# Mamba stage of a two-layer network: softplus, the bf16 thirds of B and C, and the first convolution tap move from VectorE to ScalarE and GpSimd

## Time and profile before

| what | value |
|---|---|
| median of three runs | 2367.68 us |
| profiled execution, its own time | 2369.61 us |
| profiled execution, span | 2367.1 us |
| VectorE busy, whole span | 1531.3 us (65%) |
| TensorE busy, whole span | 1923.9 us (81%) |
| ScalarE busy, whole span | 849.5 us (36%) |
| GpSimd busy, whole span | 578.2 us (24%) |
| first scan of the Mamba stage starts at | 203.48 us |

### The profile page before, as it was taken

The page is one execution under the profiler, slowest core; times in us unless marked ns, Lnnn a source line. Parts: engine busy times, 40 slices in busy tenths (PEclk is TensorE's granted clock), DMA queues, the critical chain, the costliest instruction groups (busy, mean ns, idle before and its releaser), DMA issues. The chain is left out here.

```text
span 2367.1 us, 35878 instructions
## 1 busy us (share of the span) xinstructions
PE 1923.9 (81%) x13980; PEld 1187.9 (50%) x13980; DVE 1531.3 (65%) x2744; ACT 849.5 (36%) x1336; POOL 578.2 (24%) x455
## 2 busy tenths in 40 slices
PE   5957767677564998865899999999999999984596
PEld 5732222232222554543576666666666676653475
DVE  3746989999995421123577777777777777774232
ACT  3014534335341211000545455454555545440010
POOL 0004444534541000001123232232323223231101
PEclk9977777788786899877899999999999999996798
DMA  6010000000003799612001101110110111001684
GB/s 188 1 34 0 0 0 0 0 0 0 0 1 160 280 358 342 237 43 57 26 2 41 42 8 35 41 41 2 42 42 1 41 42 36 7 2 42 193 254 129
DMA packets 49098, 163.99 MB, mean 69 GB/s; under 512 B 11670, under 2 KB 28362, under 8 KB 40042
## 3 DMA queue, kind: packets, MB, share of 16 engines
q1 hardware_dynamic: 48170, 160.22, 21.1%
q0 software_dynamic: 768, 1.57, 0.2%
HBM read 152.54 MB, written 8.45 MB: 68 GB/s over the span
## 5 line engine op out<-in xcount | busy, mean ns | idle before, releaser
L1760 PE MATMUL enc_g<-s_enc_h1T,s_enc_w 96*128 96x512 f32 x576 | 262.2, 605 | 16.3 <-ACT s_enc_h1T L1590 16.3
L514 POOL TENSOR_TENSOR s_mam_dbu<-s_mam_dtu,s_mam_b 128x1536 f32<-128x1536 f32 x64 | 221.5, 3464 | 190.2 <-ACT s_mam_b L562 109.9
L815 DVE TENSOR_TENSOR_SCAN s_mam_state<-mam_da,s_mam_dbu 128x512 f32<-128x512 f32 x192 | 220.6, 1204 | 46.5 <-ACT mam_da L602 23.7
L1547 POOL TENSOR_TENSOR s_enc_var<-s_enc_var,s_enc_neg_half 128x2 f32<-128x2 f32 x96 | 67.2, 700 | 744.3 <-DVE s_enc_var L1884 744.3
L704 PE MATMUL mam_y<-s_mam_hc,s_kept_ident 128*128 128x512 f32 x384 | 222.1, 725 | 0.7 <-DVE s_mam_hc L821 0.7
L602 ACT ACTIVATE mam_da<-s_mam_dt,s_mam_decay 128x480 f32<-128x480 f32 x192 | 124.0, 660 | 251.1 <-DVE s_mam_state L815 244.4
L1770 PE MATMUL enc_g<-s_enc_w,s_enc_gT 128*128 128x192 f32 x1152 | 199.7, 330 | 0.9 <-ACT s_enc_gT L1628 0.9
L1836 DVE TENSOR_SCALAR s_enc_kbd<-s_enc_kT,s_kept_head_rows 96x512 f32<-96x512 f32 x192 | 187.0, 1041 | 15.6 <-ACT s_enc_kT L1598 15.6
L1770 PEld LDWEIGHTS enc_g<-s_enc_w,s_enc_gT 128*128 128x128 f32 x1152 | 185.9, 190 | 5.9 <-issue 1.7
L1696 PE MATMUL enc_g<-s_enc_hT,s_enc_w_qkv 96*96 96x512 f32 x384 | 173.6, 606 | 18.0 <-ACT s_enc_hT L1590 11.7
L1760 PEld LDWEIGHTS enc_g<-s_enc_h1T,s_enc_w 96*128 96x128 f32 x576 | 106.7, 192 | 147.0 <-issue 147.0
(11 more groups left out here) (334 smaller groups left out, 3434.6 us busy)
## 6 DMA issues: line engine op xcount, KB each, us to landing
s_ffn_w<-ffn_w SPq DMA_DIRECT2D x64, 1152.0 KB, 16.6
s_enc_w<-enc_w SPq DMA_DIRECT2D x24, 576.0 KB, 8.8
s_moe_wi<-moe_wi SPq DMA_DIRECT2D x23, 576.0 KB, 5.2
s_moe_wo<-moe_wo SPq DMA_DIRECT2D x23, 576.0 KB, 5.4
s_tok_x<-x_grid SPq DMA_DIRECT2D x6, 1296.0 KB, 12.3
s_enc_rows<-enc_rows SPq DMA_DIRECT2D x12, 576.0 KB, 6.7
s_enc_w_qkv<-enc_w_qkv SPq DMA_DIRECT2D x12, 432.0 KB, 3.5
s_tok_w_raw<-tok_w SPq DMA_DIRECT2D x3, 960.0 KB
```

The source lines that it names most:

```text
L514: nc.gpsimd.tensor_tensor(dbu[s % 2][:, :, :], dtu[n % 2][:, :, :], b_sb[s % 2][:, :].unsqueeze(1).broadcast_to([P, CI, HTOK]), ALU.mult). ...
L815: nc.vector.tensor_tensor_scan(state[s % 2][:, c, :], da_bank[q % 2][:, :], dbu[s % 2][:, c, :], 0.0, ALU.mult, ALU.add).then_inc(scanned, 1)
L1760: mm = nc.tensor.matmul(ring.bank(use)[:, :], w_1[f // 2 % 2][:, j, m * P:(m + 1) * P], h1T[:, j, :], start=(j == 0), stop=(j == 1))
```

```diff
+        C_AT, BURST_AT, PROJ_AT, DT_AT, Z_AT = {2: 0, 3: 1, 4: 2}, 6, 7, {8: 0, 9: 1, 10: 2}, {11: 0, 12: 1, 13: 2}
+        CONV_AT, MID_AT, LOW_AT, SUM_AT = {3: 0, 4: 1, 5: 2}, 10, 12, {5: 0, 7: 1}
+        POOL_AT = {9: ("rest", ), 10: ("less0", "more0"), 11: ("low", "size0"), 12: ("less1", "drive0"), 13: ("more1", "size1"),
+                   14: ("less2", "drive1"), 15: ("more2", "size2", "drive2")}
...
 GpSimd
+            def rest_of(m):
+                pool.wait_ge(top_ready, m + 1)
+                ring.wait_read(pool, ("proj", m, 0))
+                need(pool, bc_ready, m)
+                nc.gpsimd.tensor_tensor(rest[:, :], bc[0:32, :], bc3[m % 2][0:32, :], ALU.subtract).then_inc(rest_ready, 1)
+
+            def low_of(m):
+                pool.wait_ge(mid_ready, m + 1)
+                nc.gpsimd.tensor_tensor(rest[:, :], rest[:, :], mid[:, :], ALU.subtract).then_inc(low_ready, 1)
+
+            def less(m, c):
+                pool.wait_ge(parts_ready, CI * m + c + 1)
+                nc.gpsimd.tensor_tensor(conv[:, c, :], dte[:, c, :], conv[:, c, :], ALU.subtract).then_inc(less_ready, 1)
+
+            def more(m, c):
+                pool.wait_ge(parts_ready, CI * m + c + 1)
+                nc.gpsimd.tensor_tensor(dt1[:, c, :], dt[m % 2][:, c, :], dt1[:, c, :], ALU.add).then_inc(more_ready, 1)
+
             def step_size(m, c):
-                pool.wait_ge(log_ready, CI * m + c + 1)
-                pool.wait_ge(max_ready, CI * m + c + 1)
-                nc.gpsimd.tensor_tensor(dt[i][:, c, :], dt1[:, c, :], dte[:, c, :], ALU.add).then_inc(dt_ready, 1)
+                pool.wait_ge(less_ready, CI * m + c + 1)
+                pool.wait_ge(more_ready, CI * m + c + 1)
+                nc.gpsimd.tensor_tensor(dt[m % 2][:, c, :], dt1[:, c, :], conv[:, c, :], ALU.add).then_inc(dt_ready, 1)
...
 ScalarE, in evacuate of "c" and "proj", in softplus_parts, and two new functions
+                    nc.scalar.activation(by_image(conv[:, i, :]), xpad[:, i, :, 0:SEQ], ACT.Identity, bias=cst[:, i, 4:5],
+                                         scale=cst[:, i, 0:1]).then_inc(conv_first, 1)
...
+                    step(nc.scalar.copy(bc3[m % 2][0:32, :], src[0:32, :]))
+                    act.sem_inc(top_ready, 1)
                     ins = nc.scalar.copy(bc[:, :], src[0:44, :])
...
-                nc.scalar.activation(dt[m % 2][:, c, :], ring.bank(use)[:, :], ACT.Identity, bias=cst[:, c, 5:6]).then_inc(ring.free(use), 1)
-                nc.scalar.activation(dte[:, c, :], dte[:, c, :], ACT.Exp, scale=-1.0).then_inc(exp_ready, 1)
+                nc.scalar.activation(dt[m % 2][:, c, :], ring.bank(use)[:, :], ACT.Relu, bias=cst[:, c, 5:6]).then_inc(ring.free(use), 1)
+                step(nc.scalar.activation(dte[:, c, :], dte[:, c, :], ACT.Exp, scale=-1.0))
+                step(nc.scalar.activation(conv[:, c, :], dte[:, c, :], ACT.Identity, bias=plus_minus[:, 0:1]))
+                step(nc.scalar.activation(dt1[:, c, :], conv[:, c, :], ACT.Ln))
+                nc.scalar.activation(conv[:, c, :], conv[:, c, :], ACT.Identity, bias=plus_minus[:, 1:2]).then_inc(parts_ready, 1)
+
+            def mid_of(m):
+                act.wait_ge(rest_ready, m + 1)
+                step(nc.scalar.copy(bc3[m % 2][32:64, :], rest[:, :]))
+                need(act, low_ready, m)
+                nc.scalar.copy(mid[:, :], rest[:, :]).then_inc(mid_ready, 1)
+
+            def low_third(m):
+                act.wait_ge(low_ready, m + 1)
+                nc.scalar.copy(bc3[m % 2][64:96, :], rest[:, :]).then_inc(bc_ready, 1)
...
 TensorE (ScalarE's copy is moved in the same way)
                 spread_c(s)
+                if s + 2 < N * NS:
+                    spread_b(s + 2)
                 for use in uses(s // NS, s % NS):
                     prepare(use)
-                if s + 2 < N * NS:
-                    spread_b(s + 2)
...
 VectorE
-                step(nc.vector.tensor_scalar(out, xpad[:, c, :, 0:SEQ], cst[:, c, 0:1], cst[:, c, 4:5], ALU.mult, ALU.add))
...
-            def thirds(m):
...
-            def softplus(m, c):
...
-                    if k == BC_AT:
-                        thirds(n + 1)
-                    if k in SOFT_AT:
-                        softplus(n + 1, SOFT_AT[k])
```

More of the change, by code:

```diff
@@ L424, in mamba @@
         half = sb("mam_neg_half", [P, 1])
+        plus_minus = sb("mam_plus_minus", [P, 2])
         g_bank = [bank(f"mam_g{i}") for i in range(2)]
@@ L428, in mamba @@
         y_bank = [bank(f"mam_y{i}") for i in range(3)]
-        C_AT, PROJ_AT, DT_AT, Z_AT, BURST_AT = {2: 0, 3: 1, 4: 2}, 9, {10: (0, 1), 11: (2,)}, {12: 0, 13: 1, 14: 2}, 8
-        CONV_AT, BC_AT, SOFT_AT, LOG_AT, SUM_AT = {3: 0, 4: 1, 5: 2}, 10, {12: 0, 13: 1, 14: 2}, {13: 0, 14: 1, 15: 2}, {5: 0, 7: 1}
+        C_AT, BURST_AT, PROJ_AT, DT_AT, Z_AT = {2: 0, 3: 1, 4: 2}, 6, 7, {8: 0, 9: 1, 10: 2}, {11: 0, 12: 1, 13: 2}
+        CONV_AT, MID_AT, LOW_AT, SUM_AT = {3: 0, 4: 1, 5: 2}, 10, 12, {5: 0, 7: 1}
+        POOL_AT = {9: ("rest", ), 10: ("less0", "more0"), 11: ("low", "size0"), 12: ("less1", "drive0"), 13: ("more1", "size1"),
+                   14: ("less2", "drive1"), 15: ("more2", "size2", "drive2")}
         def uses(n, k):
@@ L444, in uses @@
                 if k in DT_AT:
-                    out += [("dt", m, c) for c in DT_AT[k]]
+                    out += [("dt", m, DT_AT[k])]
                 if k in Z_AT:
@@ L457, in mamba @@
         for s in range(N * NS):
+            plan += [("b", 0, s + 2)] if s + 2 < N * NS else []
             plan += uses(s // NS, s % NS)
-            plan += [("b", 0, s + 2)] if s + 2 < N * NS else []
         plan += [("sum", 1, m) for m in range(2)] + [("out", 1, t) for t in range(HT)]
@@ L465, in mamba @@
         conv_ready, u_ready, z_ready = sem("mam_conv_ready"), sem("mam_u_ready"), sem("mam_z_ready")
-        bc_ready, exp_ready, corr_ready, max_ready, log_ready, dt_ready, dtu_ready = (
-            sem(f"mam_{n}_ready") for n in ("bc3", "dt_exp", "dt_corr", "dt_max", "dt_log", "dt", "dtu"))
+        conv_first, top_ready, rest_ready, mid_ready, low_ready, bc_ready = (
+            sem(f"mam_{n}") for n in ("conv_first", "bc_top_ready", "bc_rest_ready", "bc_mid_ready", "bc_low_ready", "bc3_ready"))
+        parts_ready, less_ready, more_ready, dt_ready, dtu_ready = (sem(f"mam_{n}_ready") for n in ("dt_parts", "dt_less", "dt_more", "dt", "dtu"))
         b_ready, c_full, da_ready, dbu_ready, scanned, hc_ready, y_added = (
@@ L495, in _ @@
             nc.gpsimd.memset(xpad[:, :, :, 0:3], 0.0).then_inc(setup, 1)
-            pool.wait_ge(setup, 3)
+            for i in range(2):
+                nc.gpsimd.memset(plus_minus[:, i:i + 1], 1.0 - 2.0 * i).then_inc(setup, 1)
+            pool.wait_ge(setup, 5)
+            def rest_of(m):
[3 more added lines that the diff above has]
+                nc.gpsimd.tensor_tensor(rest[:, :], bc[0:32, :], bc3[m % 2][0:32, :], ALU.subtract).then_inc(rest_ready, 1)
@@ L498, in step_size @@
             def step_size(m, c):
-                i = m % 2
-                pool.wait_ge(log_ready, CI * m + c + 1)
-                pool.wait_ge(max_ready, CI * m + c + 1)
-                nc.gpsimd.tensor_tensor(dt[i][:, c, :], dt1[:, c, :], dte[:, c, :], ALU.add).then_inc(dt_ready, 1)
+                pool.wait_ge(less_ready, CI * m + c + 1)
+                pool.wait_ge(more_ready, CI * m + c + 1)
+                nc.gpsimd.tensor_tensor(dt[m % 2][:, c, :], dt1[:, c, :], conv[:, c, :], ALU.add).then_inc(dt_ready, 1)
@@ L504, in step_size, with times_u, prepare @@
+            def times_u(m, c):
                 pool.wait_ge(dt_ready, CI * m + c + 1)
                 pool.wait_ge(u_ready, CI * m + c + 1)
-                nc.gpsimd.tensor_tensor(dtu[i][:, c, :], dt[i][:, c, :], u[i][:, c, :], ALU.mult).then_inc(dtu_ready, 1)
+                nc.gpsimd.tensor_tensor(dtu[m % 2][:, c, :], dt[m % 2][:, c, :], u[m % 2][:, c, :], ALU.mult).then_inc(dtu_ready, 1)
+            def prepare(m, what):
+                if what == "rest":
+                    rest_of(m)
+                elif what == "low":
+                    low_of(m)
+                else:
+                    {"less": less, "more": more, "size": step_size, "drive": times_u}[what[:-1]](m, int(what[-1]))
@@ L520, in rstd @@
                 nc.gpsimd.tensor_tensor(var[:, k, :], var[:, k, :], half[:, 0:1].broadcast_to([P, HT]), ALU.pow).then_inc(rstd_ready, 1)
+            rest_of(0)
             for c in range(CI):
+                less(0, c)
+                more(0, c)
+                if c == 0:
+                    low_of(0)
                 step_size(0, c)
+                times_u(0, c)
             for s in range(N * NS):
@@ L526, in _ @@
                 drive(s)
-                if n + 1 < N and k in LOG_AT:
-                    step_size(n + 1, LOG_AT[k])
+                if n + 1 < N:
+                    for what in POOL_AT.get(k, ()):
+                        prepare(n + 1, what)
```

(48 more changed lines are left out.)

## The result

| | kernel before | changed kernel |
|---|---|---|
| median of four runs | 2369.79 us | 2332.89 us |
| lowest and highest | 2366.51 to 2372.8 us | 2330.47 to 2336.28 us |
| profiled execution, span | 2367.1 us | 2328.7 us |
| the y of unit 3 is first read, right behind the last state, at | 709.77 us | 667.92 us |

The ratio is 0.9846, 95% interval 0.9831 to 0.986: the change takes 37 us off. The prediction was 2313 us, 20 us under the measured time; the range, 2294 to 2336 us, held it.

The account below looks back on a forecast made before the run. VectorE was taken to set the pace: about 26 us leave it per unit, net about 20, 60 over three units. With 5 us lost in the prologue, 2368 - 60 + 5 = 2313 us, range 2294 to 2336.

Parts of the forecast that it names:

- the thirds: Work on VectorE in each unit that prepares the next: moving it off was to save about 6 us.
- softplus: VectorE work in each preparing unit: moving it off was to save 1.8 + 6 + 6 us, all on the path.
- The first tap: Convolution operation leaving VectorE, three per preparing unit: near 2.2 us each, 6.6 us a unit.
- ScalarE's cost: States 8 to 10: 3.9 us of softplus parts against about 2 us of room, 2 us lost each, 6 in all.
- GpSimd's cost: States 10 to 15: added operations make GpSimd set 6.0 us a state, costing 5 us a unit.
- small lead: GpSimd's head start over VectorE: once gone, GpSimd was to set 6.0 us a state.
- adds and z work: TensorE: z work was to make states 11 to 13 about 6.6 us long, sharing GpSimd's loss.
- some 20 us net: Each of the three units that prepare the next was to get about 20 us shorter, 60 in all.
- the way to the first scan: The prologue, with nothing to hide twelve serial GpSimd operations behind, was to lose 5 us.
- The strongest case against: Waits on ScalarE, GpSimd and TensorE in states 7 to 15 eat all 26 us a unit: 2373 us.
- some 10 us: VectorE's idle time in a unit, so that nearly all its removed work counts as on the path.
- The lower clock: Part of the strongest case against: a lower granted clock, 0.77 before the change, stretches TensorE's adds.

## Why the prediction was right in direction and 20 us too low

**The cause of the gain.** VectorE sets the pace of this stage, and softplus and the cutting of B and C into thirds stood in its queue. With that move and its new schedule alone, the first tap and the order of B put back, the kernel took 2332.62 us for the 2332.89 us of the whole change and the 2371.24 us of the kernel before beside it. In the traces states 10 to 15, in which VectorE did this work, shrank in the whole change from 55.3 to 35.1 us a unit, three times. The prediction took about 6 us for the thirds and 13.8 us for softplus, all on the path. That was right, and it was right to count the rows in full here although a large part of them was a wait for GpSimd (the same three softplus operations took 1.8 us in the state where no GpSimd operation ran, and 6.0 us in the two others): the scans and the multiply by C, which are left, take 3.45 and 1.75 us beside a drive as without it, so the wait left these states with the work. These states also lost the 4.2 us wait for GpSimd at the start of the next unit.

**The first tap was counted at 2.2 us and was worth 0.5 us.** This is the largest term that failed: 20 us in nine places, against 3.5 us when the tap alone was moved (ratio 0.9985, 0.9975 to 0.9995; 2.8 us in the nine places by its trace), and no difference in the medians when it alone was put back (2331.68 us). The prediction itself gave the reason for softplus, one 128x512 operation stretched to 3.79 us by GpSimd, and did not use it for the tap. In the prologue, where GpSimd is idle, the same tap took 0.55 us. In the loop it comes right behind the multiply by C, 1.9 us before the running drive of GpSimd ends, as these rows of the kernel before show:

```profile
171.17 0.55 DVE L780 TENSOR_SCALAR s_mam_conv<-s_mam_xpad,s_mam_channel 128x512 f32<-128x512 f32 x1 [12.85 <-ACT s_mam_xpad L552]
...
226.45 3.44 POOL L514 TENSOR_TENSOR s_mam_dbu<-s_mam_dtu,s_mam_b 128x1536 f32<-128x1536 f32 x1 [1.36 <-DVE s_mam_state L815]
...
227.99 2.19 DVE L780 TENSOR_SCALAR s_mam_conv<-s_mam_xpad,s_mam_channel 128x512 f32<-128x512 f32 x1
230.21 2.33 DVE L782 SCALAR_TENSOR_TENSOR s_mam_conv<-s_mam_xpad,s_mam_channel,s_mam_conv 128x512 f32<-128x512 f32 x3
```

Whatever convolution operation stands first waits for that end. Without the first tap the other three went from 2.33 to 4.02 us. With the drives of those states cut to one tile of three, so that they ended before the taps began, the three taps took 2.32 us with nothing else changed, and the nine states took 15.8 us less. By the Trainium skill ("SBUF — State Buffer", "SBUF: two separate sides") VectorE and GpSimd share a pair of SBUF ports that is locked by one of them for a whole instruction, and among VectorE's operations those in a two-port mode, or with two SBUF inputs against a GpSimd operation that reads SBUF, need it. The trace agrees, as the taps wait and the multiply by C, which has one operand in PSUM, takes its 1.75 us beside a running drive.

**ScalarE's cost was 6 us a unit and measured 7.25 us.** The mechanism was right: six softplus operations, 4.0 us, between two sets of decays, and 2.05 us of it over the room that ScalarE had, in each of states 8 and 9. State 10, also taken as 2 us, was under-sized: two copies of the thirds stand there as well, and the wait is 3.15 us. With two of the six operations left out, every one of the nine waits fell by 1.50 us.

**GpSimd's cost was 5 us a unit, made equal to the 4.23 us wait that it replaced, and was almost nothing.** The prediction let GpSimd, with 6.0 us of work a state, set the pace of states 10 to 15 once its "small lead" was gone. GpSimd's own pace was right: its drives of states 12 to 15 start 5.9 to 6.0 us apart. The lead was the step that failed. ScalarE's waits make states 8 to 10 7.3 to 8.4 us long, and behind them, in unit 0, the drive of state 11 had been ready for 8.6 us when its scans began; by state 15 the lead was 1.8 us, and it just lasted to the end of the unit, where VectorE waited 0.8 us at most. So states 11 to 14 stayed at VectorE's 5.15 us, with a stray 0.2 to 0.7 us. That GpSimd was close behind shows when ScalarE made four instead of six softplus operations: VectorE's waits at the unit starts rose from 0.55, 0 and 0.80 to 1.80, 1.55 and 1.84 us. The costs of ScalarE and GpSimd were thus not to be added: what VectorE waits for the one, the other gains as lead. TensorE, whose adds and z work were expected to make states 11 to 13 6.6 us long, did not set them either: they took 5.15 to 5.8 us. This error went the other way, about 4 us a unit, and hid part of the first.

**Two costs were left out.** States 0 to 2 got 5.2 us longer over three units. The new order of B puts the first preparation matmuls behind a copy that ScalarE can make only after a scan; with B spread and copied last, as before the change, state 1 was back from 7.57 to 5.15 us, but the start of the next unit waited 2.23 instead of 0.55 us for GpSimd, the convolution states grew by 3.8 us over three units, and the kernel took the same time, 2332.04 us. And unit 3, where nothing was to change, got 4.3 us longer. Its silu burst moved from state 8 to 6 and now makes VectorE wait 2.27 us by itself, while before it ran beside the second norm on VectorE and cost 0.89 us. The norm in turn takes 3.27 us for 1.62 us, and an addition in state 1 takes 2.71 us for 0.95 us. With B spread and copied last the addition was back at 0.95 us and the norm still took 3.26 us, so the first belongs to the order of B and the second to the moved schedule; that both are waits for GpSimd was not tried by itself.

**The sum, per unit that prepares the next:** the prediction had 26.4 us removed less about 6.8 us, some 20 us net. Measured: 2.0 us for the convolution states, 19.9 us for thirds and softplus, and about 3.7 us for the wait at the unit's end; less 7.25 us for ScalarE, 1.7 us for states 0 to 2 and small waits: 16.4 us. Three times that is 49 us instead of 60. Unit 3 takes back 4.3 us, the way to the first scan 3.1 us (the prediction had 5; from the stage's first VectorE instruction, at 153.40 us before and 152.53 us after, it is 4.0 us), and 3.5 us lie behind the stage, in unchanged code: 38.4 us by the two profiles, 37 by the medians. The range held the time because two errors stood against each other, the tap (counted 14 us too high in the three units) and GpSimd (13 us too pessimistic), so that the measured time lies in it partly by luck. The strongest case against, in which ScalarE, GpSimd and TensorE would eat all 26 us of a unit, did not come; what they took was 7.25 us, all of it ScalarE's. Its terms do not give its 2373 us either: 9 us more for each of three engines is 27 us a unit on top of the 6.8, which comes to about 2395 us. The "some 10 us" that VectorE idled in a unit were 10 to 13 us of waits. The lower clock did not come: TensorE's granted clock in units 0 to 2, a mean over each unit as a share of full speed, was 0.83 to 0.90 after and 0.77 to 0.83 before.

## What to carry to other kernels

Before you count an operation's row as a saving, look at what the other engine was doing at that moment: if the operation is short elsewhere and long here, the difference is a wait, and it stays unless every operation that can meet it leaves (here 0.55 us of a 2.2 us row was the tap's own work). What is put on an engine that feeds the pace-setter costs only what exceeds its room between two deliveries, so the longest unbroken stretch matters and not the sum: 4.0 us of softplus in one piece cost 2.05 us, 2.5 us in one piece 0.55 us. A second feeder runs ahead while the pace-setter waits for the first, so their costs are not added (here GpSimd gained a lead of 8.6 us and its expected 5 us never showed). When a schedule table is moved for some units, read the unit that has no work to move as well.

## What the runs showed of the hardware that was not expected

- VectorE's wait for a GpSimd operation is booked in the profile as busy time of the operation that meets it, and ends with the GpSimd operation: three taps took 2.32 us beside no drive and 4.03 us when one still had 1.9 us to go. Counted from the end of the drive, three taps were done after 2.1 us and four after 2.65 us, and the difference, 0.5 us, is the fourth tap's own work.
- ScalarE took longer where the scale or bias was a column with a value per partition: the first tap, with both and a strided input, took 0.82 us and the additions of plus or minus one, with a bias, 0.72 us, where Exp and Ln without either took 0.62 and 0.63 us for the same 128x512 tile. These also differ in function, which no run here tells apart.
- An operation on two 128x512 f32 tiles takes GpSimd 1.27 us (the product of step size and u) and VectorE 0.69 us (the product with the gate). By the Trainium skill ("GPSIMD Engine Reference", "Elementwise — side-by-side cycle accounting") the ratio for an addition is 1.96 at 2048 elements; here it is 1.84 at 512.
